# Gate and up of a ternary feed-forward as seven block products, on one NeuronCore

## The diff under test

Gate and up of a pair form a product of 2 by 2 blocks: rows are gate and up, the inner dimension is cut in two halves of 512 channels, the columns are two halves of 512 tokens. Eight block products become seven of 12 matmuls each. POOL makes four sums of the weights' blocks for each pair (five operations of 128x512), and four sums of the blocks of x for each chunk (16 operations of 128x512 in all), which go to DRAM and are loaded again in the layout that the products read. Every one of the seven weight blocks and seven x blocks is split into high and low parts. DVE adds the products up (five operations of 128x512 per pair, from PSUM). The tile of 64 rows is still multiplied directly. The truncated inner is kept as int8 until the last pair, when POOL (three copies of 128x4096) and ACT (six copies) write it out as fp32r. The buffers are laid out anew, and the first use of each x block waits for its own load and split.

```diff
--- before.py
+++ after.py
...
+W_OPS = ("b11", "t3", "t2", "t1", "b21", "t4", "b22")
+X_OPS = ("a11", "s3", "s2", "s1", "a12", "a22", "s4")
+X_ORDER = ("a11", "a12", "s3", "a22", "s2", "s1", "s4")
+MADE_X = ("s2", "s3", "s4", "s1")
...
-    sb(ctx, "inner", [P, ICH, FCH], F32R)
+    sb(ctx, "inner", [P, 2, ICH, HT], F32R)
...
+        sb(gate_up, "inner8", [P, 2, ICH, HT], I8)
...
+    def product_ps(par):
+        lower, upper = (bank[2], bank[3]) if par == 0 else (bank[0], bank[1])
+        p1, p6, p7, p5 = lower[:, 0:HT], lower[:, HT:FCH], upper[:, 0:HT], upper[:, HT:FCH]
+        return {"b11": p1, "b21": p1, "t2": p6, "t3": p7, "t4": p7, "t1": p5, "b22": p5}
...
+        def store_sums(chunk, k):
+            sp.wait_ge(sum_made, (chunk * HK + k + 1) * len(MADE_X))
+            sp.dma_start(sum_dram[chunk, :, :, k, :].rearrange("b p t -> p b t"),
+                         x_sums[k % 2].rearrange("p a b t -> p (a b) t")).then_inc(sums_stored, 16)
+        def load_x_op(chunk, name):
+            if name in MADE_X:
+                sp.wait_ge(sums_stored, 16 * HK * (chunk + 1))
+                sp.dma_start(x_raw[name], sum_dram[chunk, MADE_X.index(name)]).then_inc(xo_in[name], 16)
+            else:
+                rows, cols = int(name[1]) - 1, int(name[2]) - 1
+                for k in range(HK):
+                    load_blocks(lambda kk: x_raw[name][:, k, :].rearrange("p (n t) -> p n t", t=P), chunk, k,
+                                ((cols, rows, 1),), xo_in[name])
...
+        sp.wait_ge(wo_used, 1)
+        load_x_op(0, "s3")
+        store_x1(per_u - 1, 0)
+        sp.wait_ge(wo_used, 3)
+        load_x_op(0, "a22")
+        load_x_op(0, "s2")
+        sp.wait_ge(proj_done[1], per_u)
+        load_x_op(0, "s1")
+        load_pair(1, 1)
+        store_x1t(per_u - 1, 0)
+        store_x1(per_u - 1, 1)
+        sp.wait_ge(x1_stored[0], 16 * per_u)
+        sp.wait_ge(turned1[0], per_u)
+        load_x_op(0, "s4")
+        store_x1t(per_u - 1, 1)
 
...
+        def make_sums(chunk, k):
+            a11, a21, a12, a22 = (x_sums[k % 2][:, kk, t, :] for kk, t in ((0, 0), (0, 1), (1, 0), (1, 1)))
+            made = (chunk * HK + k) * len(MADE_X)
+            pool.wait_ge(sums_in[k % 2], 32 * (chunk * 2 + k // 2 + 1))
+            nc.gpsimd.tensor_tensor(a22, a21, a22, ALU.add).then_inc(sum_made, 1)
+            nc.gpsimd.tensor_tensor(a21, a21, a11, ALU.subtract).then_inc(sum_made, 1)
+            pool.wait_ge(sum_made, made + 2)
+            nc.gpsimd.tensor_tensor(a11, a22, a11, ALU.subtract).then_inc(sum_made, 1)
+            pool.wait_ge(sum_made, made + 3)
+            nc.gpsimd.tensor_tensor(a12, a12, a11, ALU.subtract).then_inc(sum_made, 1)
+        def make_t(chunk, p):
+            n, par, h = p
+            made = (n + chunk * PAIRS) * T_STEPS
+            begin = isinstance(n, int) and n == 0
+            b11, b12, b21, b22 = (raw_block(par, name) for name in ("b11", "b12", "b21", "b22"))
+            pool.wait_ge(pair_in[par], pair_in_count(chunk, par, h))
+            if begin and chunk == 0:
+                pool.wait_ge(proj_done[1], per_u)
+            elif begin:
+                pool.wait_ge(piece_done[0], chunk * KT)
+            else:
+                pool.wait_ge(multiplied, product_count(chunk, n - 1, "t3"))
+            nc.gpsimd.tensor_tensor(t_raw["t3"], b12, b22, ALU.subtract).then_inc(t_made, 1)
+            if begin and chunk > 0:
+                pool.wait_ge(y_stored[0], 16 * HK * chunk)
+            elif not begin:
+                pool.wait_ge(w_ready, split_count(chunk, n - 1, "t2"))
+            if not begin:
+                pool.wait_ge(t_made, made + 1)
+            nc.gpsimd.tensor_tensor(t_raw["t2"], b22, b12, ALU.subtract).then_inc(t_made, 1)
+            pool.wait_ge(t_made, made + 2)
+            nc.gpsimd.tensor_tensor(t_raw["t2"], t_raw["t2"], b11, ALU.add).then_inc(t_made, 1)
+            if not begin:
+                pool.wait_ge(multiplied, product_count(chunk, n - 1, "t1"))
+            nc.gpsimd.tensor_tensor(t_raw["t1"], b12, b11, ALU.subtract).then_inc(t_made, 1)
+            if begin and chunk > 0:
+                pool.wait_ge(piece_done[1], chunk * KT)
+            elif not begin:
+                pool.wait_ge(multiplied, product_count(chunk, n - 1, "t4"))
+            pool.wait_ge(t_made, made + 3)
+            nc.gpsimd.tensor_tensor(t_raw["t4"], b21, t_raw["t2"], ALU.subtract).then_inc(t_made, 1)
+        def spread(chunk, half, tiles):
+            nc.gpsimd.tensor_copy(inner[:, half, tiles, :], inner8[:, half, tiles, :]).then_inc(pool_spread, 1)
...
+            pool.wait_ge(trunc_step, place(chunk, n_last - 1) * TRUNC_STEPS)
+            pool.wait_ge(multiplied, product_count(chunk, n_last, "t3"))
+            spread(chunk, 0, slice(0, 8))
+            pool.wait_ge(multiplied, product_count(chunk, n_last, "t2"))
+            spread(chunk, 0, slice(8, 16))
+            pool.wait_ge(multiplied, product_count(chunk, n_last, "b22"))
+            spread(chunk, 1, slice(10, 18))
+            if chunk < FCHUNKS - 1:
+                for k in range(HK):
+                    make_sums(chunk + 1, k)
...
+        def section(chunk, p, before, rows, after):
+            cast_w(chunk, p, "b22")
+            take_signs(before, rows)
+            copy_p1(chunk, p)
+            for name in ("b11", "t3", "t2", "t1"):
+                cast_w(chunk, after, name)
+            silu_first(chunk, p)
+            cast_w(chunk, after, "b21")
+            silu_second(chunk, p)
+            cast_w(chunk, after, "t4")
+        def spread(chunk, half, tiles):
+            nc.scalar.copy(inner[:, half, tiles, :], inner8[:, half, tiles, :]).then_inc(act_spread, 1)
...
+            p = first(n_last)
+            cast_w(chunk, p, "b22")
+            take_signs(place(chunk, n_last), P)
+            copy_p1(chunk, p)
+            act.wait_ge(multiplied, product_count(chunk, n_last, "t1"))
+            split_d(chunk, 0, 0)
+            act.wait_ge(trunc_step, place(chunk, n_last) * TRUNC_STEPS)
+            spread(chunk, 1, slice(2, 10))
+            silu_first(chunk, p)
+            act.wait_ge(multiplied, product_count(chunk, n_last, "t4"))
+            split_d(chunk, 1, 0)
+            spread(chunk, 1, slice(0, 2))
+            silu_second(chunk, p)
+            spread(chunk, 0, slice(16, 20))
+            take_signs(place(chunk, n_last + 1), P)
+            act.wait_ge(product, place(chunk, n_last + 1))
+            spread(chunk, 1, slice(18, 20))
+            for rows in (slice(0, REST), slice(REST, 2 * REST)):
+                nc.scalar.copy(inner[rows, :, GTILES, :], inner8[0:REST, :, GTILES, :]).then_inc(act_spread, 1)
...
+        def sum_firsts(chunk, p):
+            n, par, h = p
+            ps = product_ps(par)
+            dve.wait_ge(multiplied, product_count(chunk, n, "t2"))
+            dve.wait_ge(p1_copied, n + (chunk * ICH + 2))
+            nc.vector.tensor_tensor(first_sum, ps["t2"], first_sum, ALU.add).then_inc(summed, 1)
+            dve.wait_ge(summed, sum_count(chunk, n, 1))
+            dve.wait_ge(multiplied, product_count(chunk, n, "t3"))
+            nc.vector.tensor_tensor(both_up[:, 1, :], ps["t3"], first_sum, ALU.add).then_inc(summed, 1)
+        def sum_second_up(chunk, p):
+            n, par, h = p
+            dve.wait_ge(summed, sum_count(chunk, n, 2))
+            dve.wait_ge(multiplied, product_count(chunk, n, "t1"))
+            nc.vector.tensor_tensor(both_up[:, 1, :], product_ps(par)["t1"], both_up[:, 1, :], ALU.add
+                                    ).then_inc(summed, 1)
+        def sum_second_gate(chunk, p):
+            n, par, h = p
+            dve.wait_ge(multiplied, product_count(chunk, n, "t4"))
+            nc.vector.tensor_tensor(val[:, HT:FCH], product_ps(par)["t4"], first_sum, ALU.add).then_inc(summed, 1)
+        def sum_first_up(chunk, p):
+            n, par, h = p
+            dve.wait_ge(multiplied, product_count(chunk, n, "b22"))
+            nc.vector.tensor_tensor(both_up[:, 0, :], product_ps(par)["b22"], first_sum, ALU.add).then_inc(summed, 1)
...
+        def multiply_pair(chunk, p):
+            n, par, h = p
+            sum_first_up(chunk, p)
+            dve.wait_ge(silu_ready, (place(chunk, n) + 1) * 2)
+            dve.wait_ge(summed, sum_count(chunk, n, 5))
+            multiply(place(chunk, n) + 1, P, both_up[:].rearrange("p h t -> p (h t)"))
...
+        def section(chunk, p, before, after):
+            if before is None:
+                multiply_rest(chunk)
+            else:
+                multiply_pair(chunk, before)
+            split_w(chunk, p, "b22")
+            if before is None and chunk > 0:
+                for half in range(2):
+                    dve.wait_ge(y_stored[half], 16 * HK * chunk)
+            if before is None:
+                truncate_inner(place(chunk, 0), REST, inner8[0:REST, :, GTILES, :])
+            else:
```

(132 more changed lines are left out.)

957 lines of the change are left out of this document (514 added, 443 removed).

## What the kernel has to compute

```python
q, k, v = (x @ W.T + b for each of three)      # (2, 1024, 32 heads, 32)
scores = einsum('bshd,bsgd->bshg', q, k) / sqrt(32)
attn = softmax(where(scores > 0.001, scores, -inf))
x = layernorm(x + (attn applied to v) @ Wo.T + bo)
xf = x / 128.0
gate, up = xf @ w_gate.T, xf @ w_up.T          # INTER = 2752 rows each
inter_q = trunc(clip(silu(gate) * up * 128, -128, 127)).astype(int8)
down = inter_q.astype(float32) @ w_down.T
x = layernorm(x + trunc(clip(down * 128, -128, 127)).astype(int8))
```

## Where the time went without the edit

| what | value |
|---|---|
| median of 3 runs | 2122.74 us (2117.28 to 2124.56) |
| profiled execution, its own time | 2119.98 us |
| span in the profile | 2118.2 us |
| PE busy | 2057.7 us, 97% |
| DVE busy | 1062.0 us, 50% |
| ACT busy | 767.2 us, 36% |
| POOL busy | 134.0 us, 6% |
| matmuls in the trace | 10880 |
| chain that ended last, share of PE | 87% (gate and up, L1602: 44%) |
| DMA | 249.94 MB, mean 118 GB/s |

### Profiler output for the unedited kernel

One profiled execution on the slowest core, in us unless ns is written; L12 is line 12 of the kernel. 1 busy time (PEld: TensorE's weight loads), 2 busy tenths in 40 slices (PEclk: granted clock), 3 DMA queues, 4 the chain that ended last, 5 costly groups with the idle time before them and its releaser, 6 DMA issues.

```text
span 2118.2 us, 28132 instructions
## 1 busy us (share of the span) xinstructions
PE 2057.7 (97%) x10880; PEld 1689.9 (80%) x10880; DVE 1062.0 (50%) x1311; ACT 767.2 (36%) x844; POOL 134.0 (6%) x86
## 2 busy tenths in 40 slices
PE   8999999999968999999999999999999999999997
PEld 7878887888847778888888888887888888888885
DVE  3235675676567856344343434547443343434446
ACT  3335666666556732222222222223222222223222
POOL 0001111211222311000000000000000000000000
PEclk9999999999979999999999999999999999999998
DMA  6469569578295466211111113324211111113222
GB/s 195 147 189 237 170 174 240 174 191 220 85 254 179 159 211 217 79 42 49 50 50 50 50 50 137 120 68 136 87 50 41 48 50 50 50 50 134 83 68 93
DMA packets 199879, 249.94 MB, mean 118 GB/s; under 512 B 107280, under 2 KB 156560, under 8 KB 196368
## 3 DMA queue, kind: packets, MB, share of 16 engines
q1 hardware_dynamic: 199824, 249.18, 38.9%
HBM read 190.43 MB, written 58.72 MB: 118 GB/s over the span
## 4 chain that ended last, share of the span: by engine, by line
PE 87%; DVE 4%; SPq 4%; DMA 2%; issue 1%; ACT 1%; ACTq 0%; DVEq 0%
PE bank L1602 44%; PE tile_ps L752 22%; PE bank L1624 13%; PE bank L1011 4%; PE bank L1637 2%; DMA x<-o_scratch 1%; SPq L324 1%; PE pv_ps L775 1%; PE scores_ps L764 1%; SPq L341 1%; PE proj_ps L813 1%; DVE v_diag L637 1%; SPq L350 1%; SPq L389 1%; DMA w_raw<-in_w_qkv 1%
## 5 line engine op out<-in xcount | busy, mean ns | idle before, releaser
L1602 PE MATMUL bank<-xt_hi,slot_hi 128*128 128x512 f32 x1376 | 424.1, 389 | 1.3 <-DVE slot_lo L1333 0.7
L1602 PE MATMUL bank<-xt_lo,slot_hi 128*128 128x512 f32 x1376 | 423.7, 389 | 0.0
L1602 PE MATMUL bank<-xt_hi,slot_lo 128*128 128x512 f32 x1376 | 423.6, 389 | 0.0
L1333 DVE TENSOR_TENSOR slot_lo<-raw,slot_hi 128x1024 fp32r<-128x1024 f32 (+2 forms) x124 | 162.2, 1308 | 375.4 <-ACT slot_hi L1175 233.7
L752 PE MATMUL tile_ps<-x_hi,w_hi 128*128 128x512 f32 x768 | 303.0, 394 | 9.2 <-DVE x_lo L622 9.0
L1602 PEld LDWEIGHTS bank<-xt_hi,slot_hi 128*128 128x128 f32 x1376 | 257.9, 188 | 55.3 <-issue 1.1
L1602 PEld LDWEIGHTS bank<-xt_lo,slot_hi 128*128 128x128 f32 x1376 | 258.3, 188 | 53.7
L1602 PEld LDWEIGHTS bank<-xt_hi,slot_lo 128*128 128x128 f32 x1376 | 258.3, 188 | 53.7
L752 PE MATMUL tile_ps<-x_lo,w_hi 128*128 128x512 f32 x768 | 300.3, 391 | 0.0
L752 PE MATMUL tile_ps<-x_hi,w_lo 128*128 128x512 f32 x768 | 299.9, 390 | 0.0
L627 DVE TENSOR_TENSOR w_lo<-w_raw,w_hi 128x1024 fp32r<-128x1024 f32 x96 | 126.5, 1318 | 232.3 <-ACT w_hi L490 231.4
(11 more groups left out here) (119 smaller groups left out, 2069.9 us busy)
## 6 DMA issues: line engine op xcount, KB each, us to landing
w_raw<-in_w_qkv SPq DMA_DIRECT2D x96, 512.0 KB, 3.8
raw<-in_w_gu SPq DMA_DIRECT2D x86, 512.0 KB, 3.3
qkv_scratch<-stage SPq DMA_DIRECT2D x96, 256.0 KB, 3.0
raw<-in_w_d SPq DMA_DIRECT2D x32, 704.0 KB, 4.2
q_in<-qkv_scratch SPq DMA_DIRECT2D x32, 256.0 KB, 6.8
k_in<-qkv_scratch SPq DMA_DIRECT2D x32, 256.0 KB, 9.5
v_in<-qkv_scratch SPq DMA_DIRECT2D x32, 256.0 KB, 12.3
o_scratch<-o_out SPq DMA_DIRECT2D x16, 512.0 KB, 7.8
```

Of the source, the lines that this page charges most:

```text
L1333: return nc.vector.tensor_tensor(dst, src, hi.bitcast(F32), ALU.subtract)
L1602: last = nc.tensor.matmul(ps[:, h * 512:(h + 1) * 512], w[s][:, k, :], xt[:, k, h * 512:(h + 1) * 512], start=(k == 0 and m == 0), stop=(k ...
```

## On the chip

Change in run time: +0.75%.

| | before | after |
|---|---|---|
| median | 2121.47 us (2117.28 to 2124.56) | 2135.61 us (2135.23 to 2137.33) |
| ratio after to before | | 1.0075, 95% interval 1.0063 to 1.0087 |
| profiled execution, its own time | 2119.98 us | 2135.58 us |
| span | 2118.2 us | 2133.8 us |
| matmuls in the trace | 10880 | 10376 |

What follows compares the result with a forecast made beforehand. PE was taken to bound gate and up, busy for all 400 us of the stretch. 2122.7 - 114 + 30 + 20 + 8 = 2067 us, stated as 2064, between 2030 and 2102.

Steps and rivals of the forecast that it cites:

- 114 us saved: Gate and up: 504 matmuls fewer, 12 of 96 in each of 42 pairs; a pair goes from 21.7 to 19.0 us.
- 58 us of new waits: Gate and up and copies of inner: 30 us for pairs, 20 for chunk starts and sums' transfers, 8 for POOL's copies.
- 30 us for the pairs: Gate and up pairs: DVE and POOL disturb each other, sum freeing PSUM for sixth product comes late; 0.5 to 1 us each.
- 20 us for the starts: Chunk starts: more splitting and loading of x blocks, and in the first the sums' transfers meet a full DMA; 20 us together.
- 8 us for the copies of inner: After each chunk's last product: POOL's copies take 9 us each, the third is wanted 9 us later; 4 us per chunk.
- The forecast's rival: Pairs: DVE and POOL exclude each other throughout, each sum waits for both; 23.2 us a pair, kernel 2214 us; slower 0.06.

## Review

### Why the prediction was wrong

The prediction was 2064 us, from 114 us saved by 504 fewer matmuls and 58 us of new waits; the kernel took 2135.6 us. It was right that TensorE bounded gate and up before, and right that the matmuls taken away are time saved once TensorE does not wait. The saving was priced a little high: with TensorE never idle a pair of tiles took 19.30 us and not the 19.0 of the forecast, so that 42 pairs, 21.7 us each before, give about 101 us.

**The main cause.** The time came out longer because GpSimd's sums of the weight blocks stretch VectorE's operations on two SBUF inputs, and the sum that frees PSUM for the sixth of a pair's seven block products stands behind four of those in VectorE's queue. TensorE waited 56.3 us for it in 40 pairs, and a pair took 20.94 us. Moving that sum and the one that it needs ahead of the last truncating operation, and the next sum ahead of two low parts, changed nothing in the work of any engine; it brought the pair to 19.30 us and the kernel to 2069.1 us, 66.5 us below the changed kernel's 2135.6. Leaving GpSimd's weight sums out altogether brought 75.9 us (2059.7 us).

**The step that failed: 30 us for the pairs.** The forecast named the mechanism, and even the product that would wait and the sum that it would wait for. The size was off. It put 0.5 to 1 us of stall on a pair; a pair took 1.9 us more than its matmuls at the pace of before. In all, 20 pairs in each chunk took 420.4 and 421.3 us, where 1680 matmuls at 0.226 us make 380: 81 us. A low part had been seen to take 3.40 us for 1.22 beside one GpSimd addition of 2.40. In the pair read from the timeline the four operations were stretched by 0.97, 0.87, 1.10 and 1.10 us, 4.0 in all, and all of it fell ahead of the sum; the wait that it left was 1.4 us on the average. By the run with the sums earlier, the wait and the slower matmuls right after it make 65 of the 81 us. About 12 are a slower pace without any wait (84 matmuls in 19.30 us, 0.230 each, against 0.226 before; its cause was not tried), and about 5 belong to the last pair of each chunk, of which more below.

The Trainium skill (SBUF — State Buffer, Who interferes with whom) states that a VectorE instruction with two SBUF inputs contends with a GpSimd instruction that reads SBUF, and that one with at most one SBUF input outside the two-port modes does not. By that rule, the trace agrees: the subtraction on SBUF went from 1.22 to 2.20 us, and the sum whose first input is PSUM stayed at 0.68 us. The same section says that the loser blocks fully and that the winner is the one that started first. The trace agrees with that too. GpSimd's second sum of the pair began at 1010.74 us, while VectorE's truncation ran, and ended at 1012.89, 1.15 us after that had ended (1011.74). VectorE's next operation began at 1011.88 and ended at 1013.98, 1.09 us after GpSimd's sum. So each waited for the other's operation in turn and then ran for about its own time, and both came out longer (GpSimd's 2.15 for 1.29, VectorE's 2.10 for 1.22).

**20 us for the starts, which were 39 and 10.** A start is the stretch from the first product of the 64-row tile to the second pair. The forecast priced the added splitting, loading and the full DMA together. The output projection ended 10.1 us later: bias additions queued on GpSimd behind sums of x whose loads had not landed, and with these sums left out 9.9 us came back (2121.4 us for the kernel). The starts themselves took 50.4 and 54.3 us for matmuls that would take 30 each, 45 us more. The kernel before took about 6 us more than its matmuls over both chunks' gate and up, so the change added 39. A part that the term had left out is the clock: after a wait of 4 us the next matmuls came at half the pace. The timeline of TensorE at the first start of the changed kernel:

```profile
878.80 0.74 PE L1970 MATMUL bank<-s_hi,t_hi 128*128 128x512 f32 x1 [4.12 <-DVE t_lo L1635]
879.33 0.63 PE L1970 MATMUL bank<-s_lo,t_hi 128*128 128x512 f32 x1
...
882.55 0.39 PE L1970 MATMUL bank<-s_hi,t_hi 128*128 128x512 f32 x1
882.78 0.40 PE L1970 MATMUL bank<-s_lo,t_hi 128*128 128x512 f32 x1
```

The window from the wait's end to the return of the pace (busy time of PE, PEld, DVE, ACT and POOL, granted clock, DMA):

```profile
878.80:882.55 3.75, 3.75 (x10) 2.97 (x10) 3.75 (x7) 2.54 (x5) 0.00 (x0) 0.54 0.00 0
```

From 878.80 to 882.55 us most follow each other by 0.43 us and not 0.23, and the granted clock of that stretch is 0.54: nearly all of it at the lower of the two levels, 1.2 and 2.4 GHz. 49 matmuls in the two starts ran so, about 10 us of the 45. Over the whole of each start the granted clock is 0.87 and 0.84. The Trainium skill (TensorE: Matmul & The Clock Gate, Part 1) describes a gate that halves TensorE's clock when it sees too little work; by that, the trace agrees. Where the rest comes from is open. Putting the 64-row tile's work later moved 8 us of waits to the next pair and gained nothing (2136.8 us). Leaving out most of three low parts, 6 to 7 us of VectorE's work at a start by estimate, gave 1.1 and 2.5 us (2127.8 us for the kernel). One piece is shown for the second start, 10 us: it went from 54.3 to 44.3 us when GpSimd's weight sums were left out. One of them had waited 19.82 us for the store of y; that this wait is the reason was not tested by itself.

**8 us for the copies of inner, which were about 5.** Before the down projection the truncated inner is copied out of int8. GpSimd's copies of 4096 elements were priced from an fp32 copy of 512 that took 1.12 us. Timeline of GpSimd in the changed kernel, the third row being the weight sum that waited for y:

```profile
1301.61 8.23 POOL L1347 CAST inner<-inner 128x4096 fp32r<-128x4096 int8 x2 [6.96 <-PE bank L1970]
1319.71 3.61 POOL L1347 CAST inner<-inner 128x4096 fp32r<-128x4096 int8 x1 [9.87 <-PE bank L1970]
...
1497.45 2.72 POOL L1333 TENSOR_TENSOR t_sum<-pair_raw 128x512 f32<-128x512 f32 x1 [19.82 <-DMA out<-y]
```

Two copies took 8.23 us and the third 3.61, not 9 each, and TensorE did not wait for the third. They cost in another place. In the last pair VectorE's two truncating operations beside them took 4.51 and 4.45 us, and TensorE's wait for the sum behind them was 2.57 us; that pair took 23.7 us where the others took 20.9. With the sums moved earlier the wait for the sum was gone, but TensorE waited 2.26 us in each chunk for ScalarE's copies. No run left the copies out, so that this is their cost is read from the traces and not tried.

**The sum as measured.** From 114 us saved, 81 lost in the pairs (with the 5 of the copies in them), 39 in the starts and 10 in the projection, the kernel comes out 16 us slower; the profiled executions differ by 15.6. The forecast had 30 and 8 us for the pairs and the copies, where 81 were lost, and 20 for the starts and the projection, where 49 were. The slower pace is counted in the 81.

**The other side.** The forecast's rival had both engines excluding each other throughout and each sum waiting for both, 23 us a pair and 2214 us in all. For operations on two SBUF inputs they did, as the timeline shows, but only in part of each pair: with the sums moved earlier VectorE was busy for 326.8 of 380 us and TensorE never idle. The kernel got slower with a pair that was still 0.8 us shorter than the 21.7 us of before; 40 pairs of that gain were worth less than the two starts and the projection cost.

### What to carry to other kernels

Before work is moved to GpSimd, list VectorE's operations with two SBUF inputs that run in the same microseconds, and look which result behind them frees something that TensorE waits for; put that result first in the queue. A small sum that releases PSUM must not stand behind work whose deadline is a whole pair away. A saving per tile is also to be set against what each start of a stage newly needs, since the waits there, 3.6 to 6.9 us here, are in part paid a second time in the clock.

### What the runs showed of the hardware

GpSimd casts 128x4096 int8 to fp32r in 3.6 to 4.1 us, 0.9 to 1.0 ns for each element of a partition, while its fp32 copy of 128x512 took 1.12 us, 2.2 ns. VectorE's scalar operation of 1024 fp32 elements, with one SBUF input, was stretched too when it ran beside GpSimd: once 1.78 us for 0.69, on 64 partitions at the first start of the changed kernel, and 3.73 us beside a copy of inner in the kernel that takes the sums earlier and the 64-row tile's work later.
